# Two weights moved as 128 side-by-side parts of 2048 bytes instead of long rows

## The chip, the cores and the metric

The program runs on all 8 cores of one Trainium2 chip. Every core takes two of the sixteen sequences of the batch, and no core needs anything of another one, so all eight run the same instructions on other data. The time is that of the device, in microseconds (us), of the slowest of the eight cores. The kernel before took 170.93 us (median of 3 runs, 170.32 to 174.23).

## The reference

Two blocks follow each other. Both are steered by a condition `cond`, which is projected by a large weight first. L0 is attention and an MLP with `Wc` (512 x 1536) for its six modulation vectors; L1 is a gated recurrence and an MLP whose weights are rounded to -1, 0, 1, with `wa4` (1536 x 1536) as the last of a chain of five small layers (`wa0` to `wa4`) that gives its six modulation vectors.

```python
cond = jnp.concatenate([t, c], axis=-1) @ Wc + bc
a1, g1, be1, a2, g2, be2 = jnp.split(cond[:, None, :], 6, axis=-1)
h = _layernorm(x, ln1_g, ln1_b) * (1.0 + g1) + be1      # L0: attention on h, then an MLP
...
def _weight_quant(w):
    scale = 1.0 / jnp.clip(jnp.mean(jnp.abs(w)), 1e-05)
    return jnp.clip(jnp.round(w * scale), -1, 1) / scale
...
h = _rmsnorm(h, wr, 1e-06)
params = _bitlinear(h, wa4, na4, ba4)                   # L1: wa4 is rounded with _weight_quant
s_msa, sc_msa, g_msa, s_mlp, sc_mlp, g_mlp = jnp.split(params, 6, axis=1)
mx = _layernorm(x) * (1 + sc_msa[:, None, :]) + s_msa[:, None, :]
```

What matters here: no element of `wa4` can be rounded before the mean of |wa4| over the whole weight is known, and that mean needs the last byte of `wa4` in the core.

## The kernel before, in words

Each core loads all weights itself, about 27 MB, and keeps everything in its own memory. All transfers are issued by SyncE (SP) on one queue, one after another, and that queue feeds the core's 16 DMA engines; an engine takes the pieces of one transfer after those of the transfer issued before it. Nothing separates transfers on an engine, so a fast engine can be several transfers ahead of a slow one, and a transfer has landed when its last engine is done.

The order of work on every engine is written out by hand in the table `ORDER`; an engine goes through its entries of the table in that order and waits at each for the semaphores that it needs. On SP the order is: `feat`, the first half of `x`, `Wc` in two pieces of 768 KB (`load_cond0`, `load_cond0b`, line 454), the second half of `x`, `Wq`, `Wk`, `Wv`, `wa0` and `wa1`, the rest of `Wc` (1536 KB, `load_cond1`), `wa2`, `wa3`, two sixths of `wa4` (`load_p1`, `load_p0`, line 488), then, after a wait for the rounding of `wa0` and `wa1`, `W1` and `W2` (lines 478 and 479), the other four sixths of `wa4` (`load_p2`, `load_p4`, `load_p5`, `load_p3`), `rows`, and the weights of L1.

`Wc` stands in memory as 128 rows, one for a partition, of 24,576 bytes; a piece of 768 KB takes 6144 bytes out of each row, so its rows begin 24,576 bytes apart. `wa4` stands as 128 rows of 73,728 bytes, and a sixth takes 12,288 bytes out of each.

On TensorE (PE) `cond_mm0` (line 1697) multiplies with the first two pieces of `Wc`, after some filler matmuls (line 1627) that have no input to wait for. `up0:0` (line 1517) is the first matmul that needs `W1` and `W2`. `sum4` (line 1682) adds the absolute sums of `wa4` over the partitions; it needs the sums of all twelve twelfths, which ScalarE (line 692) and VectorE (line 1212) make as the sixths land. Behind `sum4` on PE stands the rest of L0 (lines 1429 and 1517), in order. Of the names: `b.i` is the sequence, `cond_sems` and `wa4_sems` are the semaphores of the pieces, and `arena1` is the place in the core where both weights land.

Of the kernel before, what the change touches and what calls it, by code (L numbers as in the profile page):

```python
# [82 lines left out]
def wait(eng, sem, b, k=1, n=1, unit=1):  # L83

    value = b.i * (n * unit) + k * unit
    if value > 0:
        eng.wait_ge(sem, value)
# [23 lines left out]
def build_program(nc, t):  # L111
# [3 lines left out]
    NB, S, D = 2, 256, 256  # L115
    P = 128
# [5 lines left out]
    O6 = 6 * D  # L122
# [9 lines left out]
    with ctx:  # L132
        def sb(name, shape, dt=f32):
            return ctx.enter_context(nc.sbuf_tensor(name, shape, dt))

        def sem(name):
            return ctx.enter_context(nc.semaphore(name))
# [50 lines left out]
        arena1 = sb("arena1", [P, 27032])  # L188
# [111 lines left out]
        wa4 = arena1[:, 0:KC4 * O6].rearrange("p (k n) -> p k n", k=KC4)  # L300
# [61 lines left out]
        wa4_sems = [sem(f"wa4_loaded{k}") for k in range(PAIRS)]  # L362
        cond_sems = [sem(f"cond_loaded{k}") for k in range(3)]

        def staged(n):
            return PLACE[n]
# [43 lines left out]
        def rounded_by(eng, n):  # L410

            for by, names in ROUND.items():
                if n in names:
                    eng.wait_ge(s[f"rounded_{by}"], names.index(n) + 1)
# [25 lines left out]
        def walk(eng, parts):  # L440

            run_pipeline(eng, parts, ORDER)


        @block.sync
        def _(sp):
            def load_feat(_):
                sp.dma_start(feat[:, :], t["feat"]).then_inc(s["feat_loaded"], 16)
                sp.dma_start(gate_bias[:, :], t["bcv"].partition_broadcast(NB)).then_inc(s["feat_loaded"], 16)

            def load_cond(k, pieces):
                def part(_):
                    lo, hi = (8 + pieces[0]) * O6, (8 + pieces[-1] + 1) * O6
                    sp.dma_start(arena1[:, lo:hi], t["Wc"][:, pieces[0] * O6:(pieces[-1] + 1) * O6]).then_inc(cond_sems[k], 16)
                return part

            def load_weights(k, *names):
                def part(_):
                    if k == 2:

                        rounded_by(sp, "wa2")
                        rounded_by(sp, "wa3")
                    if k == 3:

                        sp.wait_ge(s["x2_ready"], 2 * NB)
                    for n in names:
                        sp.dma_start(staged(n), t[n]).then_inc(group_sems[k], 16)
                return part

            def load_qkv(_):  # L470
                sp.dma_start(wq[:, :, :], t["Wq"]).then_inc(s["wq_loaded"], 16)
                sp.dma_start(wk[:, :, :], t["Wk"]).then_inc(s["wk_loaded"], 16)
                sp.dma_start(wv[:, :, :], t["Wv"]).then_inc(s["wv_loaded"], 16)

            def load_mlp(_):
                rounded_by(sp, "wa0")
                rounded_by(sp, "wa1")
                sp.dma_start(w1[:, :, :], t["W1"]).then_inc(s["mlp_loaded"], 16)
                sp.dma_start(w2[:, :, :], t["W2"]).then_inc(s["mlp_loaded"], 16)

            def load_rows(_):
                sp.dma_start(rows[:, :], t["rows"].partition_broadcast(P)).then_inc(s["w_loaded"], 16)

            def load_wa4(k):
                def part(_):
                    if k in (4, 5):
                        sp.wait_ge(s["cond_mm"], k - 3)
                    sp.dma_start(arena1[:, 2 * k * O6:2 * (k + 1) * O6], t["wa4"][:, 2 * k * O6:2 * (k + 1) * O6]).then_inc(wa4_sems[k], 16)
                return part

            def send_rows(h):
                def part(_):
                    sp.wait_ge(s["rows_turned"], h + 1)
                    sp.dma_start(t["spread"][h].rearrange("b m p -> m b p"),
                                 ada_turned_rows[h][:, :].rearrange("m (b p) -> m b p", b=NB)).then_inc(s["rows_sent"], 16)
                return part

            def fetch_rows(h, b):
                def part(_):
                    sp.wait_ge(s["rows_sent"], 16 * (h + 1))  # L500
                    sp.dma_start((rows1, rows2)[h][b], t["spread"][h, b].rearrange("(a c) p -> a (c p)", a=3).partition_broadcast(P))\
                        .then_inc(rows_fetched[h, 1 - h], 16)
                return part

            def load_x(b):

                wait(sp, s["xn1_ready"], b.back(2))
                wait(sp, s["xb_ready"], b.back(2))
                sp.dma_start(xin[b.p], t["x"][b.i]).then_inc(x_loaded[b.p], 16)

            def store(b):
                wait(sp, s["x5_ready"], b)
                sp.dma_start(t["out"][b.i // T, :, b.p], x5[b.p]).then_inc(stored[b.p], 16)


            parts = {"load_x": load_x, "store": store,
                     "load_feat": load_feat, "load_cond0": load_cond(0, (0,)), "load_cond0b": load_cond(1, (1,)),
                     "load_cond1": load_cond(2, (2, 3)),
                     "load_g0": load_weights(0, *GROUPS[0]), "load_qkv": load_qkv, "load_mlp": load_mlp,
                     "load_g1": load_weights(1, *GROUPS[1]), "load_g2": load_weights(2, *GROUPS[2]), "load_g3": load_weights(3, *GROUPS[3]),  # L520
                     "load_rows": load_rows, "send0": send_rows(0), "send1": send_rows(1),
                     "fetch01": fetch_rows(0, 1), "fetch10": fetch_rows(1, 0), "fetch11": fetch_rows(1, 1)}
            for k in range(PAIRS):
                parts[f"load_p{k}"] = load_wa4(k)
            walk(sp, parts)
            for k in range(2):
                sp.wait_ge(stored[k], 16 * (UNITS // 2))
# [1331 lines left out]
```

## Time and profile before

| what | value |
|---|---|
| median of 3 runs | 170.93 us (170.32, 170.93, 174.23) |
| the profiled execution, its time | 170.15 us |
| its span on the slowest core (core 4) | 168.4 us |
| spans of the eight cores | 161.0 to 168.4 us |
| busy shares of the span: PE, DVE, ACT, POOL | 77%, 68%, 66%, 47% |
| bytes read | 27.38 MB |

The page and the rows are of core 4 unless they name another core. A span runs from the first to the last instruction of a core; the profiled execution's time is 1.75 us more than the longest span. Rows with a window give the bytes moved per second in it (GB/s) and the mean busy share of the 16 DMA engines; that share can exceed 1 a little, as a packet is counted where it begins.

### The profile page before, as it was taken

The page shows a single profiled execution, that of the slowest core. Times are in us where ns is not written, and L with a number is a line of the kernel's source. Part 1 is how long each engine was busy: PE and PEld are TensorE (multiplying, and loading weights), DVE is VectorE, ACT ScalarE, POOL GpSimd, SP SyncE. Part 2 cuts the span into 40 slices and gives each one's busy share as a digit, 9 for nine tenths or more (in the row PEclk, how much of TensorE's full clock was granted, in tenths as well). Part 3 has the DMA queues.
Part 4 walks back from the last instruction along what each step waited for, and adds up shares of the span by engine and source line. Part 5 has one row for each costly group of instructions (what it writes and reads, how often), then busy time and mean ns, then how long its engine had stood idle before and what let it go on. Part 6 is the DMA issues. An engine that isn't in the chain of part 4 may idle for free.

```text
span 168.4 us, 2815 instructions; the slowest of 8 cores (161.0 to 168.4 us)
## 1 busy us (share of the span) xinstructions
PE 129.8 (77%) x845; PEld 84.2 (50%) x845; DVE 115.0 (68%) x368; ACT 111.2 (66%) x205; POOL 79.6 (47%) x152
## 2 busy tenths in 40 slices
PE   4385999778869897948899998978657857557581
PEld 1222675556747686825688986344423323312250
DVE  0214189965566749159943999999899999858841
ACT  2403062279999628757688899988887895456840
POOL 3060080036002014500083998899977898665411
PEclk9999999999789999995589999599999999999958
DMA  3999999999999999999950020005000000000001
GB/s 66 265 246 355 307 335 370 322 336 319 327 336 328 341 342 300 203 226 340 343 232 12 1 93 4 0 1 189 2 0 0 4 0 20 11 33 2 4 0 62
DMA packets 5095, 28.10 MB, mean 167 GB/s; under 512 B 574, under 2 KB 1238, under 8 KB 3288
## 3 DMA queue, kind: packets, MB, share of 16 engines
q1 hardware_dynamic: 5080, 27.92, 52.9%
q8 instruction: 7, 0.11, 0.3%
q14 instruction: 8, 0.07, 0.1%
HBM read 27.38 MB, written 0.54 MB: 166 GB/s over the span
## 4 chain that ended last, share of the span: by engine, by line
DMA 29%; PE 18%; DVE 18%; POOL 15%; issue 11%; ACT 4%; SPq 3%; POOLq 1%; DVEq 0%; ACTq 0%
DMA arena<-wa_dram 23%; DMA arena<-Wc_dram 6%; PE bank L1517 5%; PE bank L1442 2%; POOL ln_rstd L564 2%; PE bank L1627 2%; POOL arena L643 2%; DVE qa_am L949 2%; DVE arena L1258 2%; DVE arena L1243 2%; PE bank L1429 2%; ACT arena L849 1%; POOL so_r L564 1%; DVE ln_st L925 1%; POOL qo_r L608 1%
## 5 line engine op out<-in xcount | busy, mean ns | idle before, releaser
L1627 PE MATMUL bank<-identh 128*128 128x512 f16 x90 | 31.7, 432 | 2.6 <-POOL neg_half L540 2.1
L692 ACT ACTIVATE tern_wm<-arena 128x1536 bf16<-128x1536 f32 (+5 forms) x16 | 24.3, 1519 | 7.7 <-DMA arena<-wa_dram 7.3
L1517 PE MATMUL bank<-arena,w 128*128 128x256 f32 x64 | 17.7, 428 | 2.7 <-DMA w<-W_dram 1.6
L552 POOL TENSOR_SCALAR ada_ve_b<-ada_ss_b 128x2 f32<-128x2 f32 x6 | 1.2, 192 | 38.8 <-DVE ada_ss_b L1302 38.8
L1517 PEld LDWEIGHTS bank<-arena,w 128*128 128x128 f32 x64 | 13.4, 217 | 5.6 <-DMA w<-W_dram 2.0
L1410 PE MATMUL bank<-identh,arena 128*128 128x128 f16 x72 | 8.6, 237 | 9.9 <-ACT arena L849 8.2
L1526 PE MATMUL bank<-arena,w 128*128 128x256 f32 x64 | 14.4, 381 | 0.9 <-ACT arena L778 0.9
L1627 PEld LDWEIGHTS bank<-identh 128*128 128x128 f16 x90 | 9.4, 109 | 8.7 <-issue 2.8
L1410 PEld LDWEIGHTS bank<-identh,arena 128*128 128x128 f16 x72 | 5.0, 104 | 16.6 <-ACT arena L849 11.9
L1526 PEld LDWEIGHTS bank<-arena,w 128*128 128x128 f32 x64 | 12.0, 190 | 2.5 <-ACT arena L778 1.0
L627 POOL TENSOR_TENSOR arena<-arena,rows 128x256 f32<-128x256 f32 x12 | 11.4, 963 | 0.7 <-DVE arena L940 0.6
L1608 PE MATMUL bank<-tern_wm,arena 128*128 128x512 bf16 x32 | 8.9, 379 | 3.0 <-ACT arena L858 1.3
L1212 DVE TENSOR_REDUCE absum<-arena 128x1 f32<-128x1536 f32 x4 | 7.0, 1745 | 6.1 <-DMA arena<-wa_dram 6.1
L699 ACT ACTIVATE arena<-arena,winv 128x1536 int16<-128x1536 f32 (+1 forms) x6 | 10.6, 1784 | 0.7 <-DVE winv L1231 0.5
L598 POOL TENSOR_SCALAR arena<-arena,winv 128x1536 int16<-128x1536 f32 x2 | 3.7, 1879 | 14.7 <-DVE arena L1243 14.7
L1449 PE MATMUL bank<-arena 128*128 128x256 f32 x32 | 8.8, 424 | 0.5 <-ACT arena L767 0.5
L794 ACT ACTIVATE arena<-arena 128x256 bf16<-128x256 f32 (+1 forms) x12 | 7.5, 626 | 2.3 <-DVE arena L940 1.9
L778 ACT ACTIVATE arena<-bank,feat 128x256 f32<-128x256 f32 x16 | 6.6, 469 | 2.8 <-PE bank L1517 2.8
L803 ACT ACTIVATE arena<-bank 128x256 bf16<-128x256 f16 (+1 forms) x16 | 6.8, 426 | 1.9 <-PE bank L1410 1.8
L1449 PEld LDWEIGHTS bank<-arena 128*128 128x128 f32 x32 | 6.9, 219 | 2.2 <-ACT arena L767 0.9
L731 ACT ACTIVATE arena<-bank,mod_shift,mod_scale 128x256 f32<-128x256 f32 x8 | 4.1, 558 | 5.7 <-PE bank L1429 4.5
L1429 PE MATMUL bank<-ident,arena 128*128 128x128 f32 x32 | 6.0, 316 | 1.8 <-DVE arena L1028 1.1
(208 smaller groups left out, 346.2 us busy)
## 6 DMA issues: line engine op xcount, KB each, us to landing
arena<-wa_dram SPq DMA_DIRECT2D x7, 1536.0 KB, 30.5
w<-W_dram SPq DMA_DIRECT2D x2, 1024.0 KB, 18.1
arena<-wm_dram SPq DMA_DIRECT2D x1, 2048.0 KB, 24.5
w<-wa_dram SPq DMA_DIRECT2D x1, 1792.0 KB, 16.7
arena<-Wc_dram SPq DMA_DIRECT2D x2, 768.0 KB, 9.1
arena<-Wc_dram SPq DMA_DIRECT2D x1, 1536.0 KB, 20.0
rows<-rows_dram SPq DMA_DIRECT2D x1, 1280.0 KB, 43.9
arena<-spread_dram SPq DMA_DIRECT2D x3, 384.0 KB, 3.5
```

Of the source, the lines that this page charges most:

```text
L627: gp.tensor_tensor(z3[j][b.p], mx[b.p], nrow[("ni", "nf", "ng")[j]], ALU.mult).then_inc(s["z3_ready"], 1)
L692: sc.activation(weight_junk[:, 2 * H * C - size:2 * H * C], x, ACT.Abs, accum_out=absum[:, j:j + 1]).then_inc(s["absum_act"], 1)
L699: sc.activation(out, place, ACT.Copy, scale=winv[:, j:j + 1]).then_inc(s["rounded_act"], 1)
L794: sc.activation(junk[k][b.p], src(b), ACT.Square, scale=scale, accum_out=ss[:, column_of(b)]).then_inc(s[ready], 1)
L1212: ve.tensor_reduce(absum[:, j:j + 1], summand(n), AX.X, ALU.add, apply_absolute_value=True).then_inc(s["absum_dve"], 1)
L1410: last = te.transpose(unit_bank(b, which).bitcast(f16)[:, a * P:(a + 1) * P], zh[:, (first + a) * P:(first + a + 1) * P, 0], identh[:, :])
L1429: last = te.transpose(out[:, a * 256 + b_ * P:a * 256 + (b_ + 1) * P], src[:, b_, a * P:(a + 1) * P], ident_[:, :])
L1449: last = te.matmul(bank[bk_][:, j * D:(j + 1) * D], xT[:, k, j * P:(j + 1) * P], w[:, k, :], start=k == 0, stop=k == K - 1)
L1517: last = te.matmul(bank[3 - q % 2][:, m * S:(m + 1) * S], w1[:, k, (2 * q + m) * P:(2 * q + m + 1) * P], h2T[:, k, :], start=k == 0, stop= ...
L1526: last = te.matmul(bank[3][:, c * S:(c + 1) * S], w2[:, k, c * P:(c + 1) * P], g[:, k, :], start=k == 0, stop=k == HC - 1)
L1608: last = te.matmul(unit_bank(b, which), qTm[b.p][:, k * P:(k + 1) * P], tern["wm1"][:, k, col:col + 512], start=k == 0, stop=k == C - 1)
L1627: te.matmul(bank[bk_][:, :], identh[:, :], identh[:, :].unsqueeze(1).broadcast_to([P, 4, P]), start=True, stop=True)
```

## The change

`Wc` becomes three tensors, one for each of its transfers, and every transfer is laid out as blocks of 128 parts, one part of 2048 bytes (512 numbers) for each partition, side by side: 262,144 bytes a block. A piece of 768 KB is 3 blocks, the rest of `Wc` 6, a sixth of `wa4` 6. The transfer names partition, block and number, so a partition's share comes in 3 or 6 parts that begin 262,144 bytes apart, where it came as one run of 6144 or 12,288 bytes. Where the bytes land in the core is the same, and so are the number of transfers, their order, their sizes, their semaphores and all other instructions.

```diff
-                    sp.dma_start(arena1[:, lo:hi], t["Wc"][:, pieces[0] * O6:(pieces[-1] + 1) * O6]).then_inc(cond_sems[k], 16)
+                    sp.dma_start(arena1[:, lo:hi].rearrange("p (i n) -> p i n", n=2 * D), t[f"Wc{k}"].rearrange("i p n -> p i n")).then_inc(cond_sems[k], 16)
...
-                    sp.dma_start(arena1[:, 2 * k * O6:2 * (k + 1) * O6], t["wa4"][:, 2 * k * O6:2 * (k + 1) * O6]).then_inc(wa4_sems[k], 16)
+                    sp.dma_start(arena1[:, 2 * k * O6:2 * (k + 1) * O6].rearrange("p (i n) -> p i n", n=2 * D),
+                                 t["wa4"][k].rearrange("i p n -> p i n")).then_inc(wa4_sems[k], 16)
...
-        "Wc": np.concatenate([rows_on_partitions(L0["Wc"][:, h * 3 * d:(h + 1) * 3 * d]) for h in range(2)], axis=1),
...
+    Wc = np.concatenate([rows_on_partitions(L0["Wc"][:, h * 3 * d:(h + 1) * 3 * d]) for h in range(2)], axis=1)
+    for k, x in enumerate(np.split(Wc, (6 * d, 12 * d), axis=1)):
+        a[f"Wc{k}"] = np.ascontiguousarray(x.reshape(P, -1, 2 * d).transpose(1, 0, 2))
...
+    a["wa4"] = np.ascontiguousarray(a["wa4"].reshape(P, 6, -1, 2 * d).transpose(1, 2, 0, 3))
```

## Rows read from the trace of the kernel before

**Rows 1.** Spans of all cores, with the mean granted TensorE clock.
```profile
core 0: 166.2 us, clock 0.881
core 4: 168.4 us, clock 0.936
...
core 6: 161.0 us, clock 0.958
core 7: 167.0 us, clock 0.913
```

**Rows 2.** DMA busy tenths in 40 slices of 4.2 us, core 4.
```profile
DMA  3999999999999999999950020005000000000001
```

**Rows 3.** Chain of work that ended last, core 4: start, length (us), what.
```profile
2.38 10.56 DMA arena<-Wc_dram
...
34.11 38.92 DMA arena<-wa_dram
73.08 1.36 issue
```

**Rows 4.** PE in order of time, core 4: start, length, line; idle before, releaser.
```profile
12.99 1.06 PE L1697 MATMUL bank<-arena,feat 128*32 128x256 f32 x12 [0.81 <-DMA arena<-Wc_dram]
...
50.78 1.99 PE L1517 MATMUL bank<-arena,w 128*128 128x256 f32 x8 [1.63 <-DMA w<-W_dram]
...
69.00 3.62 PE L1526 MATMUL bank<-arena,w 128*128 128x256 f32 x16
74.91 0.36 PE L1682 MATMUL bank<-absum,ones 128*128 128x12 f32 x2 [2.30 <-ACT tern_wm L692]
...
80.79 6.02 PE L1517 MATMUL bank<-arena,w 128*128 128x256 f32 x16 [1.11 <-ACT arena L731]
```

**Rows 5.** The same of core 6.
```profile
71.04 0.29 PE L1682 MATMUL bank<-absum,ones 128*128 128x12 f32 x2
76.14 3.72 PE L1517 MATMUL bank<-arena,w 128*128 128x256 f32 x16 [1.11 <-ACT arena L731]
```

**Rows 6.** Busy by window, core 4: length, engines' busy; PEclk, DMA share, GB/s last.
```profile
6.00:9.40 3.40, 2.65 (x8) 1.31 (x9) 1.85 (x11) 0.23 (x2) 1.10 (x4) 1.00 1.01 246
12.90:17.00 4.10, 2.58 (x21) 1.38 (x22) 1.90 (x8) 1.40 (x3) 0.00 (x0) 1.00 1.06 357
67.00:73.00 6.00, 5.61 (x28) 4.60 (x26) 0.73 (x5) 3.35 (x6) 2.63 (x6) 1.00 0.95 213
79.00:85.00 6.00, 4.89 (x14) 3.68 (x13) 5.58 (x14) 3.48 (x7) 0.10 (x1) 0.50 1.07 344
```

**Rows 7.** Window 13 to 14 us: core 4 (lowest GB/s), core 1 (highest).
```profile
13.00:14.00 1.00, 1.00 (x13) 0.40 (x13) 0.00 (x0) 0.00 (x0) 0.00 (x0) 1.00 1.04 326
13.00:14.00 1.00, 1.00 (x14) 0.45 (x8) 0.00 (x0) 0.38 (x1) 0.00 (x0) 1.00 1.10 410
```

**Rows 8.** Window 52 to 60 us: core 2 (lowest GB/s), core 0 (highest).
```profile
52.00:60.00 8.00, 7.22 (x50) 5.99 (x50) 5.74 (x24) 5.77 (x9) 0.88 (x2) 1.00 1.01 326
52.00:60.00 8.00, 7.22 (x43) 5.67 (x42) 4.11 (x14) 5.17 (x10) 0.00 (x0) 0.80 1.01 351
```

**Rows 9.** DMA issues of the page: KB each, us to landing.
```profile
arena<-wa_dram SPq DMA_DIRECT2D x7, 1536.0 KB, 30.5
...
arena<-Wc_dram SPq DMA_DIRECT2D x2, 768.0 KB, 9.1
arena<-Wc_dram SPq DMA_DIRECT2D x1, 1536.0 KB, 20.0
```

**Rows 10.** SP in order of time: start, length, line of each issue.
```profile
1.91 0.90 SPq L454 DMA_DIRECT2D arena<-Wc_dram  x2
...
31.78 3.00 SPq L488 DMA_DIRECT2D arena<-wa_dram  x4
...
50.70 0.33 SPq L467 DMA_DIRECT2D arena<-wi_dram  x1
```

**Rows 11.** Waits of PE for `W1` and `W2`, core 0: total, times, longest.
```profile
PE bank L1517 <- DMA w<-W_dram: 3.1, 1, 3.1
```

## The prediction

> **What bounds the kernel now.** I read the slices first. The DMA engines are full from the second slice to the twentieth, about 4 to 80 us, and nearly idle later [rows 2]. The kernel is a load of some 24 MB followed by compute. The chain of waits comes next: in its first 73 us it rests twice on a transfer, on the second piece of `Wc` until 12.94 (2.38 + 10.56) and on the last sixth of `wa4` until 73.03 (34.11 + 38.92) [rows 3]. The second sounds like a 39 us transfer; it is a place in a queue, since the engines were full all the time. What counts is how fast the whole stream runs. After 73 us no transfer stands on the chain.
>
> PE's timeline shows where compute meets the stream on core 4: PE idles 0.81 us before the second half of `cond_mm0`, 1.63 us before `up0:0` for `W1`/`W2`, and 2.30 us before `sum4`, as its work is done at 72.62 (69.00 + 3.62) and the sums of the last sixth come at 74.9 [rows 4]. Core 6 has no such idle: its `sum4` runs at 71.04, 3.9 us earlier [rows 5], and its span is 7.4 us shorter [rows 1]. The difference is more than the wait: after it core 4 runs at a granted clock of 0.50, the lower level of 1.2 GHz, in 79 to 85 us [rows 6], where 16 matmuls of line 1517 take 6.02 us and core 6's take 3.72 [rows 4, 5]. So a late last sixth costs twice.
>
> The windows give the stream's speed by layout. I divide GB/s by the DMA share, as packets are counted where they begin. From 6 to 9.4 us only the 6144-byte rows of `Wc` move: 246 / 1.01 = 244 GB/s. From 12.9 to 17 us come `Wq`, `Wk`, `Wv`, `wa0` (2048 bytes a partition, side by side, the form that the change gives to the others) and the head of `wa1`: 357 / 1.06 = 337 [rows 6]. In 13 to 14 us, nearly all of that form, the ends over the cores are 326 / 1.04 = 313 and 410 / 1.10 = 373 [rows 7]. In 52 to 60 us only 12,288-byte rows of `wa4` move: 326 / 1.01 = 323 to 351 / 1.01 = 348, middle 335 [rows 8].
>
> **The change part by part.** No instruction is added, removed or moved; only the rates of transfers can change.
>
> *First two pieces of `Wc`*: 1.57 MB [rows 9]. At 244 GB/s 6.4 us, at 337 it is 4.7 us: 1.7 us less. Nothing is known of the first microseconds, where the stream starts up, so the ends are 0 and 2.2 us less (at 373). I take 1.7, because the rate jumps at the very place where the queue passes from `Wc` to `Wq`.
>
> *Rest of `Wc` and `wa4`*: seven transfers of 1.57 MB [rows 9], 11.0 MB. At 335 GB/s 32.8 us; at 337 32.6; at the ends of the 2048-byte form, 313 and 373, 35.1 and 29.5 us. So between 2.3 us more and 3.3 us less; I take 0.2 less, the value of the longer window. Here the row already moves at the new form's rate, so there is little to win.
>
> A rule speaks against this part: the Trainium skill, "DMA: Bandwidth & Descriptors", section "Why small descriptors are slow (HBM only)", gives every packet some 3 cycles beside its 32-byte beats. By it six parts of 64 + 3 cycles take 402 where one run of 384 + 3 takes 387; as an estimate 3.9% longer, 1.3 us on 32.8, and the sum below would be 169.5. That the windows of the two forms show the same rate speaks against so much, as then the engines are not what limits.
>
> *Issuing on SP*: six times the parts may take SP longer to issue. Two pieces of `Wc` take 0.90 us, four sixths 3.00 us [rows 10]. Between no growth and growth by the number of parts (2.7 and 18 us) SP is done with the last sixth by 50, before its next transfer, which starts at 50.70 [rows 10]; the engines live on their backlog meanwhile. I cost it at nothing; without the backlog each sixth could begin up to 3.75 us late (15 / 4).
>
> **The sum on core 4.** The stream gains 1.7 us at `Wq` and 1.9 at the last sixth, which lands at 71.1. PE gains its 0.81 us at `cond_mm0`; `up0:0` then waits for a `W2` that is 1.7 us earlier, so PE gains 1.7 there and is done at 70.9 instead of 72.6; `sum4` runs at 73.0 instead of 74.9 and PE still idles about 2.1 us, so the slow clock stays. End: span 168.4 - 1.9 = 166.5. Core 0 (166.2 us [rows 1]) waits 3.1 us for `W2` [rows 11] and falls by 1.7 to 164.5; core 7 meets the last sixth like core 4 and falls to about 165; core 6 hardly gains. Core 4 stays slowest: 170.15 - 1.9 = 168.2 us. The profiled execution lies 0.8 us under the median of 170.93, so against that median the forecast is 1.6% less.
>
> **The rivals.**
>
> *`wa4` gets faster too* (0.25). At 373 GB/s the stream gains 1.7 + 3.3 = 5.0 us, the last sixth lands at 68.0, before PE is ready (72.62 - 0.81 - 1.63 = 70.2). `sum4` runs 4.7 us earlier, PE does not idle, and if it keeps its clock 6.02 - 3.72 = 2.3 us more go: core 4 161.4. Core 0, which gains at most its 3.1 us wait and some tenths at `Wc`, would then be slowest at about 162.7: 164.5 us. For it: the best cores of rows 7, and cores whose last sixth is early. Against it: core 4 itself is the worst of rows 7.
>
> *`Wc` is slow because the stream starts there, not for its layout* (0.13). Then only 0.2 us go: 170.0. For it: the first 9 us have no other long window to compare. Against it: full engines at 244 GB/s for 3.4 us, long after the first bytes.
>
> *Parts cost engine time* (0.15). At 313 GB/s the 11.0 MB take 2.3 us more, `Wc` gives 1.7 back: 170.8. The page named above would give 169.5.
>
> *Parts of one partition collide in memory* (0.07), the case on the other side. An engine now fetches 3 or 6 parts that begin 262,144 bytes apart, where it read on. If these fall on the same part of memory, all eight transfers could run as `Wc` does now: 11.0 MB at 244 GB/s are 45.1 us, 12.3 more, nothing gained at the start: 182.4. It costs from the point where the rate falls below 11.0 / (32.8 + 1.7) = 319 GB/s, and costs 2% below 290. For it: this chip's memory minds addresses, as shown by the rows of `Wc`, and by `rows`, where all partitions read the same 10 KB while the stream falls to 213 GB/s [rows 6]. Against it: at any moment 16 engines stand at different partitions, as in `Wq`. The Trainium skill, "DMA: Bandwidth & Descriptors", section "Latency and other measured facts", reports near full rate for rows 512 KiB apart and half of it from 4 MiB up; by that 256 KiB is harmless, and no run here shows it.
>
> **How the numbers follow.** The forecast, 168.2, has 0.40; its own range is 166.3 to 169.8. A measurement of this kernel tells 2% from no change, so faster means under 167.5 and slower over 174.3. Faster: the 0.25 of the first rival and a third of the forecast's chance, as 0.7 us less on the stream does it: 0.39. Slower: 0.07, and 0.01 of the parts that cost time: 0.08. The rest, 0.53, lies within 2%. The range, 164.0 to 171.3, holds the forecast, most of the faster case, the case without a gain at `Wc` and most of the costing parts; it leaves out the collision and the edges.
>
> **What would show it.** In the changed kernel's profile the window 6 to 9.4 us should reach some 330 GB/s and the second piece of `Wc` land near 11.2; PE's idle before the second half of `cond_mm0` should be gone; the idle before `up0:0` on core 0 should stay, with its end 1.7 us earlier; the last sixth should land near 71 on the slowest core. A window of `wa4` alone at 323 to 348 GB/s confirms that part, over 360 gives the first rival, under 319 the last two. I am wrong if the early window stays near 244, or if the stream gains and the end does not, because another wait than `sum4` ends last.

## The result, and the profile after

The change makes the kernel slower by 1.5%: the ratio of after to before is **1.0146, 95% interval 1.0108 to 1.0185**, with medians of 171.51 us (20 runs, 170.00 to 175.64) and 169.78 us (20 runs, 167.42 to 174.23). The comparisons leave out runs in which one half of the chip was disturbed, but the profiled executions of e5, e7, e9, e12, e13 and e17 below are such runs. The prediction said 168.2, a gain of 1.1% on its profiled execution, with a range up to 171.3: the sign is wrong, and the median lies just outside.

The spans of the changed kernel, one row a core, with the mean granted clock:

```profile
core 0: 163.7 us, clock 0.958
...
core 3: 168.2 us, clock 0.947
...
core 5: 168.2 us, clock 0.914
core 6: 168.2 us, clock 0.957
```

The profiled execution took 170.0 us, with 168.2 on the slowest core; before it was 170.15 and 168.4 [rows 1]. The two profiles alone would say "no change". The medians say 1.7 us. The profiled execution of the change is the fastest of its 20, and the trace shows below that the one of before lost time at a slow clock.

**The head of the stream came earlier.** In the window rows (length, busy time of the engines, granted clock, DMA share, GB/s) core 4 now shows, from 6 to 9.4 and from 12.9 to 17 us:

```profile
6.00:9.40 3.40, 2.67 (x8) 1.31 (x9) 1.85 (x11) 0.21 (x2) 1.11 (x4) 1.00 1.03 342
12.90:17.00 4.10, 2.67 (x17) 1.93 (x15) 2.17 (x11) 1.40 (x3) 0.00 (x0) 1.00 1.09 373
```

342 / 1.03 = 332 GB/s in the first, where 244 stood [rows 6]; over the eight cores it is 321. PE in order of time on core 4 (start, length, line) has all 24 matmuls of `cond_mm0` in one piece; the 0.81 us of idle [rows 4] are gone, and so is `Wc` from the chain [rows 3]:

```profile
7.34 3.75 PE L1628 MATMUL bank<-identh 128*128 128x512 f16 x10
11.03 1.93 PE L1698 MATMUL bank<-arena,feat 128*32 128x256 f32 x24
12.89 0.66 PE L1430 MATMUL bank<-ident,arena 128*128 128x128 f32 x4
```

**The end of the stream came later, not earlier.** The chain of work that ended last, core 3 (start, length, what):

```profile
34.82 1.14 SPq L488
36.01 4.57 SPq L488
40.63 10.23 SPq L488
50.90 24.28 DMA arena<-wa_dram
75.23 1.36 issue
```

The last sixth of `wa4` lands at 50.90 + 24.28 = 75.18, where the slowest core had 73.03 [rows 3]. The chain of each core tells where this decides. It runs through that landing on cores 3, 5 and 6 (75.18, 73.13 and 75.54), the three of 168.2 us, while on cores 0, 1, 4 and 7 it runs through the later landing of `wo`. As a mean of the eight cores, the last of a core's 16 DMA engines is done with the last sixth at 72.7 us; before it was 70.4.

PE on core 3 behind that landing shows why the profiled spans hardly differ:

```profile
70.24 3.62 PE L1527 MATMUL bank<-arena,w 128*128 128x256 f32 x16
77.06 0.36 PE L1683 MATMUL bank<-absum,ones 128*128 128x12 f32 x2 [3.21 <-ACT tern_wm L693]
...
82.94 3.72 PE L1518 MATMUL bank<-arena,w 128*128 128x256 f32 x16 [1.11 <-ACT arena L732]
```

`sum4` (now line 1683) runs at 77.06, 2.15 us later than at 74.91 on the slowest core of before [rows 4]. But the 16 matmuls of line 1518 take 3.72 us here and took 6.02 there, at a granted clock of 0.50, the lower level. 6.02 - 3.72 = 2.3 us: what the stream lost, this core had back at the clock. Core 6 is like it, while core 5, with its sixth two microseconds earlier, takes 5.44 us for them at a granted clock of 0.53 from 79 to 85 us. PE idled longer here than on core 4 of before, 3.21 against 2.30 us, and kept its clock, so idling longer did not by itself bring the lower level.

**SP is held.** SP in order of time, core 3 (start, length, line of the issue):

```profile
1.99 0.96 SPq L454 DMA_DIRECT2D arena<-Wc_dram  x2
11.78 10.10 SPq L488 DMA_DIRECT2D arena<-wa_dram  x2
34.82 21.27 SPq L488 DMA_DIRECT2D arena<-wa_dram  x4
56.13 5.35 SPq L482 DMA_DIRECT2D rows<-rows_dram  x1
61.58 0.55 SPq L467 DMA_DIRECT2D arena<-wi_dram  x1
```

The four sixths hold SP for 21.27 us where it was 3.00, and `wi` is issued at 61.58 where it was 50.70 [rows 10]. The DMA engines do not starve meanwhile. The slices of core 3 and its packets:

```profile
DMA  2999999999999999979970030005000000000001
DMA packets 10087, 28.10 MB, mean 167 GB/s; under 512 B 574, under 2 KB 1238, under 8 KB 9176
```

So two things are new, parts that are more in number and a held SP, and the experiments have to tell which of them cost.

The rate of `wa4`, which the table below gives for each kernel, is read from a window in which hardly anything else moves, 52 to 64 us: GB/s divided by DMA share, each a mean of the eight cores. Before it was 336.7, after 321.1. One of the rows, core 5 of after:

```profile
52.00:64.00 12.00, 10.80 (x88) 8.90 (x86) 8.09 (x30) 9.33 (x19) 1.22 (x3) 1.00 1.02 322
```

### The profile page after: what moved, and what is told of

Its sections match the earlier page's. It is cut to its first block, busy times and chain, and to the rows that moved or that the text cites. A ratio compares the mean times of both kernels' runs of the same rounds, so it can differ in the third digit from the quotient of the medians.

```text
span 168.2 us, 2815 instructions; the slowest of 8 cores (163.7 to 168.2 us)
## 1 busy us (share of the span) xinstructions
PE 132.7 (79%) x845; PEld 85.2 (51%) x845; DVE 114.8 (68%) x368; ACT 111.3 (66%) x205; POOL 79.7 (47%) x152
## 4 chain that ended last, share of the span: by engine, by line
PE 25%; DVE 18%; DMA 15%; POOL 12%; SPq 11%; issue 10%; ACT 7%; POOLq 1%; DVEq 0%; ACTq 0%
DMA arena<-wa_dram 14%; SPq L488 9%; PE bank L1628 5%; PE bank L1518 4%; PE bank L1443 2%; PE bank L1609 2%; DVE qa_am L950 2%; DVE arena L1259 2%; DVE arena L1244 2%; PE bank L1430 2%; PE bank L1422 2%; SPq L478 1%; POOL ln_rstd L565 1%; ACT arena L850 1%; PE bank L1698 1%
## 5 line engine op out<-in xcount | busy, mean ns | idle before, releaser
L1628 PE MATMUL bank<-identh 128*128 128x512 f16 x90 | 33.7, 458 | 2.0 <-POOL neg_half L541 2.0
L1518 PE MATMUL bank<-arena,w 128*128 128x256 f32 x64 | 17.0, 416 | 1.9 <-ACT arena L732 1.9
L1527 PE MATMUL bank<-arena,w 128*128 128x256 f32 x64 | 14.4, 381 | 0.9 <-ACT arena L779 0.9
L1628 PEld LDWEIGHTS bank<-identh 128*128 128x128 f16 x90 | 10.1, 117 | 9.1 <-issue 4.4
L1609 PE MATMUL bank<-tern_wm,arena 128*128 128x512 bf16 x32 | 10.4, 431 | 2.2 <-ACT arena L859 0.9
L628 POOL TENSOR_TENSOR arena<-arena,rows 128x256 f32<-128x256 f32 x12 | 11.4, 961 | 0.7 <-DVE arena L941 0.6
L1450 PE MATMUL bank<-arena 128*128 128x256 f32 x32 | 7.7, 382 | 0.5 <-ACT arena L768 0.5
L619 POOL TENSOR_TENSOR arena<-arena 128x512 f32<-128x512 f32 x2 | 2.5, 1270 | 9.8 <-ACT arena L711 9.8
```

Source lines behind the costliest of these rows:

```text
L628: gp.tensor_tensor(z3[j][b.p], mx[b.p], nrow[("ni", "nf", "ng")[j]], ALU.mult).then_inc(s["z3_ready"], 1)
L1450: last = te.matmul(bank[bk_][:, j * D:(j + 1) * D], xT[:, k, j * P:(j + 1) * P], w[:, k, :], start=k == 0, stop=k == K - 1)
L1518: last = te.matmul(bank[3 - q % 2][:, m * S:(m + 1) * S], w1[:, k, (2 * q + m) * P:(2 * q + m + 1) * P], h2T[:, k, :], start=k == 0, stop= ...
L1527: last = te.matmul(bank[3][:, c * S:(c + 1) * S], w2[:, k, c * P:(c + 1) * P], g[:, k, :], start=k == 0, stop=k == HC - 1)
L1609: last = te.matmul(unit_bank(b, which), qTm[b.p][:, k * P:(k + 1) * P], tern["wm1"][:, k, col:col + 512], start=k == 0, stop=k == C - 1)
L1628: te.matmul(bank[bk_][:, :], identh[:, :], identh[:, :].unsqueeze(1).broadcast_to([P, 4, P]), start=True, stop=True)
```

## The experiments

| kernel | ratio to before, interval | `wa4`, GB/s | last sixth landed, us |
|---|---|---|---|
| before | 1 | 336.7 | 70.4 |
| the change | 1.0146, 1.0108 to 1.0185 | 321.1 | 72.7 |
| e1 head of `Wc` in parts | 0.9856, 0.9809 to 0.9904 | 339.9 | 69.1 |
| e2 `wa4` in parts | 1.0127, 1.0050 to 1.0203 | 318.9 | 72.1 |
| e3 `wa4` in blocks of long rows | 0.9833, 0.9775 to 0.9891 | 339.7 | 68.2 |
| e4 `wa4` in rows with gaps | 1.0046, 0.9992 to 1.0100 | 316.7 | 71.9 |
| e5 `wa4` block by block | 1.0058, 1.0005 to 1.0111 | 303.3 | 70.3 |
| e7 blocks with gaps | 1.0030, 0.9969 to 1.0091 | 311.4 | 70.5 |
| e8 SP held | 0.9989, 0.9947 to 1.0031 | 339.7 | 69.6 |
| e9 all in blocks of long rows | 0.9871, 0.9799 to 0.9943 | 340.6 | 68.2 |
| e10 head parts, `wa4` blocks | 0.9895, 0.9814 to 0.9976 | 338.9 | 69.5 |
| e11 `wa4` in parts of 6144 | 0.9868, 0.9802 to 0.9935 | 336.6 | 68.9 |
| e12 all of `Wc` in parts | 0.9855, 0.9796 to 0.9913 | 336.8 | 69.9 |
| e13 head and `wa4` in parts | 1.0102, 1.0037 to 1.0166 | 310.3 | 72.6 |
| e14 `wa4` in parts of 1024 | 1.0320, 1.0246 to 1.0393 | 299.1 | 74.3 |
| e15 `wa4` in parts of 4096 | 0.9949, 0.9883 to 1.0015 | 337.2 | 69.7 |

The landing is the last engine's, as a mean of the eight cores; in e5, where a sixth moves in six transfers, it is that of the last of the six. Rates and landings are of one profiled execution each. e16 and e17, the last two runs, change two sixths alone and are told below. The experiments ran on four chips, and each ratio is to the kernel before on the same chip. The diffs give the line that moves the data; the layout in memory is made to match. All start from the kernel before.

### The change taken apart: e1, e2

```diff
+ if k < 2: sp.dma_start(arena1[:, lo:hi].rearrange("p (i n) -> p i n", n=2 * D), t[f"Wc{k}"].rearrange("i p n -> p i n"))   # e1
```

> Only the first two pieces of Wc (768 KB each) are laid out in parts of 2048 bytes; the rest of Wc and wa4 stand as before. In the changed kernel wa1 landed 0.9 us earlier than before (mean of the cores' last engine, 21.2 against 22.1), the rest of Wc had given that back, and the last sixth of wa4 landed 2.3 us later (72.7 against 70.4). If the gain at the start is of the layout and lasts, the last sixth lands at about 69.5 and the time is some 168.9 against 169.8 of before (ratio 0.995). If a gain at the start is always given back later in the stream (the rate follows from what the memory gives over the whole load), the last sixth lands at 70.4 and the ratio is 1.000.

Measured: 168.26 us, 0.9856. That is below both cases of the expectation, 0.995 and 1.000. The second piece of `Wc` lands at 11.4 us on the mean, where it was 12.6. The head alone is worth what the prediction gave the whole change. The rate from 6 to 9.4 us is less steady than the landing: with the same head it is 288 GB/s here, 292 in e10 and 242 in e12, where the change showed 321.

```diff
+ sp.dma_start(arena1[:, 2 * k * O6:2 * (k + 1) * O6].rearrange("p (i n) -> p i n", n=2 * D), t["wa4"][k].rearrange("i p n -> p i n"))   # e2
```

> Only wa4 is laid out in parts of 2048 bytes; Wc stands as before. All three theories of the loss (parts of 2048 bytes cost more for each byte; six times the parts fill the queue and hold SP; parts of one partition 262,144 bytes apart meet in memory) expect the whole loss here and no gain at the start: the sixths 6% slower, the last sixth landing at 72.3 to 73 (mean over the cores), time 171.6 to 172.5, ratio 1.011 to 1.016. The rival is that the rest of Wc, or the shift of the stream at the start, made the loss: then ratio 1.000 to 1.005.

Measured: 171.89 us, 1.0127, as the three theories of the loss said. `wa4` in parts is the loss.

### Place or number of parts: e3, e4, e5, e7

```diff
+ sp.dma_start(arena1[:, 2 * k * O6:2 * (k + 1) * O6], t["wa4"][k])   # e3: a sixth is a block of 128 rows of 12,288 bytes
```

> Each sixth of wa4 is a block of its own in memory, 128 rows of 12,288 bytes side by side; transfers move rows of 12,288 bytes as before, 128 each. If parts or the queue make the loss, this is as before: last sixth at 70.4, ratio 1.000, SP issues four sixths in 3 us. If moving a sixth to one place in memory (and no longer rows 73,728 bytes apart) makes the loss, it shows here too: last sixth 72 or later, ratio 1.01.

Measured: 167.06 us, 0.9833, a gain that neither case foretold. The rate is much as before (339.7 and 336.7 GB/s). By the middle one of a core's 16 engines (the time when half of them are done) the last sixth lands 0.8 us earlier (66.8 for 67.6); the rest of the 2.2 us is that the last engine comes 1.5 us behind it and not 2.8. With the same sixths e10 shows 3.2, so why the time fell is not settled. SP is as quick as before, as its row on core 3 shows:

```profile
31.19 2.97 SPq L488 DMA_DIRECT2D arena<-wa_dram  x4
```

```diff
+ t["wa4"][:, 6 * k:6 * (k + 1), 0:2 * D]   # e4: rows as before, 256 bytes of gap behind each 2048
```

> wa4 stands in rows as before, but every 2048 bytes are followed by 256 unused ones, so that a sixth moves in 768 parts of 2048 bytes whose starts are 2304 bytes apart in a row. If the number of parts makes the loss (by their cost on the engines or by the queue), this is as with wa4 alone in parts: last sixth 72.3 to 73, ratio 1.011 to 1.016, SP held for some 20 us by the four sixths. If the jump of 262,144 bytes makes it, this is as before: ratio 1.000 to 1.003 though SP is held as long.

Measured: 1.0046, 316.7 GB/s. There is no jump of 262,144 bytes here, and the rate is that of e2. In time it is between the two cases.

```diff
+ for i in range(6):
+     lo = 2 * k * O6 + i * 2 * D
+     sp.dma_start(arena1[:, lo:lo + 2 * D], t["wa4"][k, i]).then_inc(wa4_sems[k], 16)   # e5
```

> Layout of wa4 as in the change (each sixth six blocks of 128 parts of 2048 bytes), but every block is a transfer of its own, so the parts are walked one block after the other and a jump of 262,144 bytes comes 5 times a sixth and not with every part. Number and size of parts are the same. Theory A (each part of 2048 bytes costs engine time whatever its neighbour): last sixth landed 71.5 to 73 us on the mean over cores, SyncE again held over 15 us in the four sixths, ratio 1.008 to 1.018 as in wa4 alone in parts (1.0127). Theory B (the jumps between blocks are what costs): the last sixth lands near 68.2 us as with blocks of long rows, ratio 0.980 to 0.990. Theory C (the full queue holds SyncE and the late issue costs): as A, since the queue gets as many parts, 1.008 to 1.018.

Measured: 1.0058. Its interval reaches into the range of A and C and stays clear of B's. The sixth lands no later than before, 70.3 us, though the rate is the second lowest of all: the time goes with the landing, not with the rate alone. In 35 to 42 us, where the first two sixths move, the rate is 326 GB/s (317.6 in e2, 341.4 before); in 52 to 64 us it is 303. That no theory had foretold; e16 takes it up.

```diff
+ t["wa4"][k][:, :, 0:2 * D]   # e7: blocks as in e3, 256 bytes of gap behind each 2048
```

> wa4 in one block a sixth as in the experiment with blocks of long rows (0.9833), but each row of a block is six parts of 2048 bytes with 256 bytes between them, so that the transfer is 768 parts and not 128 rows. No far jumps at all. Theory A (number of parts): the whole gain of the blocks is lost again by 1.3 to 2.1 points, ratio 0.996 to 1.006, SyncE held over 15 us in the four sixths. Theory B (jumps and far places): the gain stays, 0.980 to 0.988. Theory C (late issue): as A.

Measured: 1.0030. The gain of the blocks is gone, 2.0 points, with every row in its block and no far jump. So distance is not what costs: far parts (e2, 318.9 GB/s) and near ones (e4 and e7, 316.7 and 311.4) are alike. The Trainium skill, "DMA: Bandwidth & Descriptors", section "Latency and other measured facts", tells, for copies between tensors in HBM, of half the rate at a row pitch of 4 MiB and of no such loss at 512 KiB. The traces of e2 and e4 agree that 262,144 bytes do no harm.

### A held SP: e8

```diff
+ HELD = {4: 0, 5: 2, 3: 4}
...
+ if k in HELD:
+     sp.wait_ge(wa4_sems[HELD[k]], 16)
```

> Layouts as in the kernel before. Only the issue is made late: ahead of three of the last four sixths of wa4 SyncE waits for an earlier sixth to have landed (the sixth two ahead of the one to be issued), so that it is held to about 60 us, as in the change (56), while the engines always have more than one transfer queued. Theory A (parts cost engine time, being held costs nothing): ratio 0.997 to 1.004, last sixth landed 70 to 71 us. Theory C (SyncE held, everything behind it issued late): 1.008 to 1.018, with the transfers behind wa4 (wi, wf, wg) late by 2 us or more.

SP of this kernel, core 3:

```profile
31.13 28.17 SPq L492 DMA_DIRECT2D arena<-wa_dram  x4
59.35 0.42 SPq L482 DMA_DIRECT2D rows<-rows_dram  x1
```

Measured: held to 59 us, longer than in the change, and 0.9989; `wi` lands 0.7 us later than before. The late issue by itself costs nothing that shows. What this does not imitate is a queue full of parts; the sixths queue here as few long rows.

### Do the pieces add: e9, e10, e12, e13

```diff
+ sp.dma_start(arena1[:, lo:hi], t[f"Wc{k}"])                           # e9: each piece of Wc a block of long rows
+ sp.dma_start(arena1[:, 2 * k * O6:2 * (k + 1) * O6], t["wa4"][k])     # e9 and e10: wa4 as in e3; e10 has the head of e1
```

> Every piece of Wc and every sixth of wa4 is a block of its own in memory, 128 rows of 6144 or 12,288 bytes side by side; no part is shorter than a row. If the gain of the head of Wc comes from the rows standing side by side and not from short parts, it adds to that of the blocks of wa4: ratio 0.966 to 0.976 (0.9856 x 0.9833 = 0.969), second piece of Wc landed near 11.4 us. If short parts are what helped the head: second piece near 12.6 us and ratio 0.980 to 0.986, that of the blocks of wa4 alone.

Measured: 0.9871, a miss. The second piece of `Wc` lands at 11.2 us, as early as with short parts, though the window from 6 to 9.4 us shows 282 GB/s and not 321. So rows of 6144 bytes do as well once they stand side by side: what was slow before was their pitch of 24,576 bytes. But the time is no better than that of e3 or e1 alone.

> The two parts that each gained, together: the first two pieces of Wc in parts (alone 0.9856) and each sixth of wa4 as a block of long rows (alone 0.9833), the rest of Wc as before. If the gains add: 0.965 to 0.973. If the second only buys time in front of another wait, as with all pieces as blocks (0.9871): 0.980 to 0.990.

Measured: 0.9895, the second of the two cases. The chain suggests why the gains do not add. The slowest core of e9, core 6:

```profile
52.39 26.78 DMA arena<-wo_dram
80.64 1.46 ACT arena L699
```

No core of e3 or e9 has the last sixth on its chain. It runs through `wo`, which comes behind `wa4`, `rows` and three small weights and lands at 79.17 here; the chain of five cores of e3 and five of e9 goes that way. That wait was there before as well (80.37 on core 0) and ends last once `wa4` is early enough. This is read from the chains and not shown by a run that moves `wo`; and in e10 the slowest core, core 6, still has the last sixth on its chain, landing at 71.51.

```diff
+ sp.dma_start(arena1[:, lo:hi].rearrange("p (i n) -> p i n", n=2 * D), t[f"Wc{k}"].rearrange("i p n -> p i n"))   # e12: for all k; e13: for k < 2, and wa4 as in e2
```

> All of Wc in parts as in the change, wa4 as before. With the head of Wc alone in parts the ratio was 0.9856, with wa4 alone in parts 1.0127, the whole change 1.0146; if these multiply, the rest of Wc (3.1 MB) must carry 1.0146 / (0.9856 x 1.0127) = 1.017. Theory D (the rest of Wc in parts is a loss of its own, as it cost about as much time per byte as wa4 does): ratio 0.996 to 1.006. Theory E (costs do not add; the head's gain is kept as long as wa4 stays in long rows): 0.984 to 0.992.

Measured: 0.9855, theory E. (The rest of `Wc` is 1.57 MB; the 3.1 of the expectation is a slip.) In parts it costs no time that shows against e1, though by the middle engine it takes 4.9 us where it took 4.4.

> The change without its middle: the first two pieces of Wc and wa4 in parts, the rest of Wc in rows as before. Theory D (the pieces' ratios multiply): 0.9856 x 1.0127 = 0.998, range 0.993 to 1.003. Theory E (what the head gains is lost in wa4 whatever the rest of Wc does, since a slower wa4 sets the end by itself): 1.008 to 1.016, like the change as a whole.

Measured: 1.0102, theory E. With `wa4` in parts the head's gain does not reach the end: 1.0102 against 1.0127 without it, with intervals that overlap. All of the loss is in `wa4`.

### The size of the parts: e11, e14, e15

```diff
+ arena1[:, 2 * k * O6:2 * (k + 1) * O6].rearrange("p (i n) -> p i n", n=6 * D)   # e11; e14: n=D; e15: n=4 * D
```

> wa4 side by side in parts as in the change, but of 6144 bytes: 256 parts a sixth and not 768, two blocks 786,432 bytes apart. Theory A (a cost for each part, whatever its place): between the blocks of 128 rows (0.9833) and the parts of 2048 bytes (1.0127) by the number of parts: 0.9833 + 128/640 x 0.029 = 0.989, range 0.984 to 0.994, SyncE held in the four sixths for less than 8 us. Theory B (the walk across far places costs): 1.00 or above.

Measured: 0.9868 with SP held 7.91 us, in theory A's range and far from B's.

> wa4 side by side in parts of 1024 bytes, 1536 parts a sixth. Theory A, a cost for each part: by the line through 128 rows (0.9833) and 768 parts (1.0127), 0.0000459 for each part more, 1.0127 + 768 x 0.0000459 = 1.048, range 1.03 to 1.07; rate over 36 to 60 us (340 GB/s in long rows, 320 to 325 in parts of 2048) 300 to 310 GB/s. Theory F, one fixed loss as soon as a transfer is not of whole rows: 1.008 to 1.02, 320 GB/s, like the parts of 2048.

Measured: 1.0320, at the low end of theory A's range and far above F's.

> wa4 side by side in parts of 4096 bytes, 384 parts a sixth. Theory A, a cost for each part: 0.9833 + 256 x 0.0000459 = 0.995, range 0.989 to 1.001; rate over 36 to 60 us 330 to 336 GB/s. If the cost of a part is hidden until its own transfer is short (parts of 6144 lost nothing that shows): 0.983 to 0.989 and 337 to 341 GB/s.

Measured: 0.9949, the value of theory A, but 337.2 GB/s (337.7 over 36 to 60 us), that of the other case; the interval of the time holds both. Packets of the queue in 52 to 64 us (number, MB, share) for e3, e15, e2 and e14, on a core near its kernel's mean rate, core 2, 1, 1 and 2:

```profile
q1 hardware_dynamic: 375, 4.06, 99.4%
```
```profile
q1 hardware_dynamic: 1027, 4.02, 98.0%
```
```profile
q1 hardware_dynamic: 1888, 3.78, 97.8%
```
```profile
q1 hardware_dynamic: 3571, 3.62, 101.2%
```

At the same busy share fewer bytes are moved in more packets. From the mean rates, an engine takes 12,288 x 16 / 339.7 GB/s = 579 ns for 12,288 bytes in one piece (e3), 617 in six parts (e2) and 657 in twelve (e14): 7 to 8 ns for each part more. In two or three parts it is 584 and 583, 5 and 2 ns for each part more, which is within what cores differ. These are means and no fixed price: the change moves `wa4` at 340 GB/s from 52 to 58 us, like long rows, and at 300 from 58 to 64 (e2: 324 and 313; before: 342 and 333).

### Why `Wq` had the same parts and no loss: e16, e17

```diff
+ if k < 2:                                     # the other four sixths as in e3
+     for i in range(6):                        # e16
+         lo = 2 * k * O6 + i * 2 * D
+         sp.dma_start(arena1[:, lo:lo + 2 * D], t["wa4p"][k, i]).then_inc(wa4_sems[k], 16)
...
+     sp.dma_start(arena1[:, 2 * k * O6:2 * (k + 1) * O6].rearrange("p (i n) -> p i n", n=2 * D), t["wa4p"][k].rearrange("i p n -> p i n"))   # e17
```

> The first two sixths of wa4 as six transfers each, a block of 128 parts of 2048 bytes at a time, one part for each partition (the form in which Wq moves); the other four sixths as blocks of 128 long rows. SyncE has issued the first two before they move. Theory A (each part of 2048 bytes costs, in whatever order): 315 to 325 GB/s over 35 to 42 us (GB/s by DMA share, mean of the cores; long rows 339 to 341), the two sixths take 10.0 to 10.3 us from the landing of wa3 (middle engine; long rows 9.3), ratio 0.9833 + 0.0294 / 3 = 0.993. Theory G (what costs is that an engine fetches several parts for one partition one after the other): 334 to 342 GB/s, 9.2 to 9.5 us, ratio 0.980 to 0.988.

> The same, but each of the first two sixths is one transfer with six parts of 2048 bytes for each partition, as in the change; the other four sixths as blocks of long rows. By theories A and G alike 314 to 322 GB/s over 35 to 42 us, 10.0 to 10.3 us from the landing of wa3 to that of the second sixth, and a third of what six sixths in parts lose: ratio 0.988 to 0.998.

The window from 35 to 42 us on core 6, e16 and then e17:

```profile
35.00:42.00 7.00, 6.82 (x24) 5.24 (x25) 3.02 (x9) 6.36 (x9) 4.38 (x9) 0.76 1.05 355
```
```profile
35.00:42.00 7.00, 6.82 (x24) 5.39 (x24) 2.54 (x8) 5.87 (x8) 4.36 (x9) 0.76 0.96 306
```

355 / 1.05 = 338 and 306 / 0.96 = 319 GB/s. Over the eight cores it is 335 and 322, in the ranges of theory G. In these two executions the same 1536 parts of 2048 bytes run nearly as fast as long rows when a transfer has one part for each partition, and 4% slower when an engine fetches six parts for one partition in a row. From the landing of `wa3` to that of `W1`, behind both sixths, the middle engine takes 12.4 us in e16, 13.3 in e17 and 12.5 in e3. (The expectation's stretch, up to the second sixth, cannot be read by engine in e16, where a sixth moves in six transfers.) In e17 SP is done with both at 20.7 us, long before they move, so the issue of these two is not in this loss. In e16 it is held until 32.7, when they begin to move, and still they run faster.

But theory G is not shown. The cores of e17 run apart, from 290 GB/s on core 4 to 350 on core 7. And the change itself, with six parts for each partition in these two sixths, reads 333 over the eight cores in this window, as much as e16, and e13 reads 335. Core 6 of the change:

```profile
35.00:42.00 7.00, 5.44 (x24) 4.19 (x24) 2.24 (x7) 5.66 (x7) 4.37 (x9) 1.00 1.05 353
```

From `wa3` to `W1` the change takes 12.9 us, between e16 and e17; e1, all in long rows there, takes 12.9 too. The time of e16 speaks for theory A: 0.9959 (0.9902 to 1.0016) holds its 0.993 and lies above the 0.980 to 0.988 of G. e17 is at 169.56 us against 170.12, without a ratio. So the order of the parts remains a guess.

The rule that the prediction cited from the Trainium skill, "DMA: Bandwidth & Descriptors", section "Why small descriptors are slow (HBM only)", a fixed price for every packet, gave 3.9% as an estimate for six parts. Measured are 4.9% (336.7 / 321.1) in the change and 6.5% (e2 against e3). In size it was near where the prediction took the trace for an objection. But a price of every packet would slow all parts of 2048 bytes alike, and the 335 GB/s of e16 and the 333 and 340 of the change in the windows above speak against that form of it.

What stays open: why parts of 2048 bytes cost in one stretch and hardly in another, and why the last four sixths of e5, one part for each partition too, ran at 303 GB/s. There SP issues 24 transfers while they move, and it was not tried apart. Nor does any run move a tensor's place in memory alone, which every new layout does as well.

## Why the prediction was wrong, step by step

- **The bound** was read rightly. The engines stay full to about 75 us, the stream sets the end, and the cores with the latest last sixth are the slowest.
- **The first two pieces of `Wc`**: right in kind, too large. 1.7 us were taken; the second piece lands 1.2 us earlier on the mean of the cores, and `wa1` 0.9. The cause was right in "layout", and e9 shows that it is the pitch and not the short parts that matters.
- **The rest of `Wc` and `wa4`** is the step that failed. 0.2 us less was taken. By the middle engine the rest of `Wc` takes 4.8 us where it took 4.4. `wa4`, 9.44 MB, takes 9.44 / 321.1 = 29.4 us where at 336.7 it took 28.0. Together that is 1.8 us more, near the end of +2.3 that stood in the text. The error was one of choice between the ends: the rate of `Wq` to `wa0` [rows 6, 7] was carried over to `wa4`, and e2 and e13 show that `wa4` in parts of the same size does not keep it (318.9 and 310.3 GB/s). The two forms differ in one thing that the text passed over, one part for each partition in a transfer there and six here; that this makes the difference is not shown. The eight cores of before confirm the window (335 GB/s), but it is short: over the kernels with the same head the same transfers read 327 (e16) to 345 (e3) in it.
- **Issuing on SP**: wrong in size, right in price as far as e8 can show. The bound of 18 us was even passed, 21.27, and SP was not done by 50.
- **The sum on core 4**: 1.9 us earlier was said for the last sixth, 2.3 later was measured. By the middle engine `wa1` is 0.6 us earlier; then the rest of `Wc` loses 0.4, `wa2` and `wa3`, whose layout is unchanged, 0.3, the first two sixths 0.3 and the last four 1.5, which makes 1.9 later (69.5 for 67.6). The last engine comes 3.2 us behind the middle one and not 2.8, the other 0.4. So the two terms above are not all of it.
- **`W2` earlier** failed with it. `up0:0` on core 0 was to end its wait 1.7 us earlier; it starts at 50.59 and not at 50.86, 0.3 earlier, and its wait is shorter, 1.23 us in place of 3.1 [rows 11], because PE came later. On the mean of the cores `W2` lands 1.3 us later (51.3 for 50.0). A head that is early is of no use where the last sixth is late (e13).
- **That the slow clock stays** was wrong for two of the three slowest cores of the profiled execution of after, and hid the loss there.
- **The rivals**: "parts cost engine time" (0.15) is nearest to what happened, at 321 instead of 313 GB/s, though no fixed cost of a part is shown. Its time, 170.8, was too low, as it counted the head's 1.7 us in full. The collision of far parts fell with e4 and e7, a faster `wa4` with e2, and `Wc` slow because the stream starts there with e1.
- **The chances**: 0.53 for within 2% holds the result; the range ended 0.2 us too low.

## What to carry to other kernels

Let a transfer's rows stand side by side in memory and be long: six blocks of 128 rows of 12,288 bytes for `wa4` gave 0.9833 (e3), and the same for the pieces of `Wc` makes their head as fast as short parts do (e9). Do not take the rate of a form from a few microseconds of another transfer with the same part size; how many parts an engine fetches for one partition may count, too (e16 and e17, not settled). And when a stream sets the end, look at the transfer that lands next: here `wo` seems to take over after some 1.5%, and two gains that each were real did not add.

## What the runs showed of the hardware that was not expected

- Rows of 6144 bytes at a pitch of 24,576 run at 247 GB/s over 6 to 9.4 us (mean of the cores before); side by side their second piece lands 1.4 us earlier (e9).
- SP is held longer by more parts: the four sixths take 2.97 us in 128 rows each (e3), 7.91 in 256 parts (e11), 15.44 in 384 (e15), 21.27 in 768 (the change) and 22.11 in 1536 (e14, which had waited on the two sixths before for 21.79). The number of transfers counts as well: the 1536 parts of the first two sixths take 11.05 us in two transfers (e17) and 23.55 in twelve (e16). An issue held by waits instead, with a queue of transfers ahead, cost nothing that shows (e8).
- Against 340 GB/s in long rows (e3), six parts of 2048 bytes for one partition in a transfer cost 5 to 9% of the rate over 52 to 64 us (321 in the change, 310 in e13), twelve of 1024 bytes 12% (e14), and three of 4096 less than 1% (e15).
